# Attention scores from two float32r parts in place of three bf16 parts, with even and odd heads on the two halves of the array

### Which function is being tuned?

```python
def layer_a(x):                                    # x: 1 x 4096 x 256, 16 heads of 16
    q, k, v = rope(xn @ Wq.T), rope(xn @ Wk.T), xn @ Wv.T       # xn = layernorm(x)
    dot = einsum('bhqd,bhkd->bhqk', q, k) / sqrt(16)
    return einsum('bhqk,bhkd->bhqd', softmax(dot), v) @ Wu.T + bu
def layer_b(x):
    q, k, v = split(xn @ Wqkv + bqkv)
    attn = einsum('bhtd,bhsd->bhts', q, k) / sqrt(16) + rel_bias     # clipped distance 128, causal mask
    return einsum('bhts,bhsd->bhtd', softmax(attn), v) @ Wout + bout
x = x + layer_a(x);  x = x + ffn(layernorm(x))      # ffn: 8 experts, each takes its top 512 tokens
x = x + layer_b(x);  x = x + ffn(layernorm(x))      # hidden width 512, silu(W1 x) * (W3 x), W2
```

### Which lines change?

Queries and keys are rounded to float32r for a first part, and the rest is rounded to float32r for a second. Three products of parts (high-high, and the two of high and low) and two rows for the shift make 50 contraction rows. Even heads of a group of four lie on SBUF partitions 0 to 49 and odd heads on 64 to 113, so that scores of even heads run on one 64-row half of the array and those of odd heads on the other. ScalarE casts once and VectorE subtracts once per chunk; the second cast and GpSimd's third subtraction are gone. The parts take eight bytes a value in DRAM and not six; they are loaded with the same number of copies per key chunk and two more per query block. Near the diagonal of layer b the banks are cut in another way, and the band is added in ten pieces per query block and not eight. `find_shift` is changed in the same way (left out here).

```diff
@@ -18,11 +18,14 @@
 EPS = 1e-5
 MASKED = -1e30
 
-TERMS = ((0, 0), (0, 1), (0, 2), (1, 0), (1, 1), (2, 0))
-RUNS = (((0, 0, 1), (1, 0, 1), (2, 0, 1), (3, 1, 1), (4, 1, 1), (5, 2, 1)),
-        ((0, 0, 3), (3, 0, 2), (5, 0, 1)))
-ROWS = len(TERMS) * HD
-SHIFTS = 3
+SHIFTS = 2
+SHIFT_ROW = 2 * HD
+LAST_TERM = SHIFT_ROW + SHIFTS
+RUNS = (((0, 0, 1), (HD, 0, 1), (LAST_TERM, 1, 1)),
+        ((0, 0, 2), (LAST_TERM, 0, 1)))
+ROWS = LAST_TERM + HD
+HALF = 64
+PAIRS = GROUP // 2
 KEYS = 8
 SAFE_SCORE = 40.0
 SAFE_BIAS = 20.0
...
@@ -156,9 +160,9 @@
         qk = S.sb("qk", [P, 2, 4, QW])
         square = S.sb("square", [P, 4, QW], BF16)
         heads = S.sb("heads", [P, HEADS], BF16)
-        parts = [S.sb(f"part{i}", [P, 2, 4, QW], BF16) for i in range(3)]
+        parts = [S.sb(f"part{i}", [P, 2, 4, QW], F32R) for i in range(2)]
         v = S.sb("v", [P, 2, VT, HEADS, 2 * HD])
-        zero = S.sb("zero", [SHIFTS * HEADS, N], BF16)
+        zero = S.sb("zero", [SHIFTS * HEADS, N])
         top = S.sb("top", [HEADS, steps, 2])
         most = S.sb("most", [HEADS, 2])
         lane_flag, all_flag = S.sb("lane_flag", [P, 1]), S.sb("all_flag", [P, 1])
@@ -203,12 +207,12 @@
             sp.wait_ge(shift_zero, 1)
             sp.dma_start(shift_dram.rearrange("s h n -> (s h) n"), zero[:, :]).then_inc(shift_stored, 16)
             def store_parts(c):
-                for i, done in enumerate((highs, mids, lows)):
+                for i, done in enumerate((highs, lows)):
                     sp.wait_ge(done, c + 1)
                     for m in range(4):
                         half = slice(m // 2 * (HD // 2), (m // 2 + 1) * (HD // 2))
                         sp.dma_start(qk_dram[1 - m % 2, i, half, :, c * QW:(c + 1) * QW].rearrange("i h n -> h i n"),
-                                     parts[i][:, c % 2, m, :]).then_inc(stored[c % 2], 16)
+                                     parts[i][:, c % 2, m, :].bitcast(F32)).then_inc(stored[c % 2], 16)
 
             for c in range(steps):
                 sp.wait_ge(v_taken, 2 * (c + 1))
...
@@ -295,15 +299,10 @@
 
                 b = c % 2
                 if c >= 2:
-                    act.wait_ge(stored[b], 16 * 12 * (c // 2))
+                    act.wait_ge(stored[b], 16 * 8 * (c // 2))
                     act.wait_ge(lows, c - 1)
                 act.wait_ge(rot, c + 1)
                 nc.scalar.copy(parts[0][:, b], qk[:, b]).then_inc(highs, 1)
-
-            def mid(c):
-
-                act.wait_ge(rests, c + 1)
-                nc.scalar.copy(parts[1][:, c % 2], qk[:, c % 2]).then_inc(mids, 1)
 
             act.wait_ge(ready, 3)
             root(0)
@@ -334,8 +333,6 @@
                 if c >= 1:
                     act.wait_ge(norms, c)
                 nc.scalar.activation(square[:, :, :], qk[:, b], ACT.Square).then_inc(squared, 1)
-                if c >= 1:
-                    mid(c - 1)
                 if rope:
                     if c >= 2:
                         act.wait_ge(v_stored[b], 16 * (c // 2))
...
@@ -377,9 +365,6 @@
                         last = nc.gpsimd.tensor_tensor(prod[:, 2 * i + 1], qk[:, b, 2:4, :],
                                                        table[:, b:b + 1, :].to_broadcast([P, 2, QW]), ALU.mult)
                     last.then_inc(odd_products, 1)
-                if c >= 1:
-                    third(c - 1)
-            third(steps - 1)
             pool.wait_ge(lane_flags, 1)
             nc.gpsimd.partition_all_reduce(all_flag[:, :], lane_flag[:, :], P, RMAX).then_inc(flag, 1)
 
@@ -411,13 +396,14 @@
                                                    rstd[:, b, t:t + 1], ALU.subtract, ALU.mult)
                 last.then_inc(xn_ready, 1)
 
-            def rest(c):
+            def low(c):
 
                 b = c % 2
                 dve.wait_ge(highs, c + 1)
                 dve.wait_ge(rot, c + 1)
-                dve.wait_ge(squared, c + 1)
-                nc.vector.tensor_tensor(qk[:, b], qk[:, b], parts[0][:, b], ALU.subtract).then_inc(rests, 1)
+                if c >= 2:
+                    dve.wait_ge(stored[b], 16 * 8 * (c // 2))
+                nc.vector.tensor_tensor(parts[1][:, b], qk[:, b], parts[0][:, b].bitcast(F32), ALU.subtract).then_inc(lows, 1)
 
             def highest(c):
                 dve.wait_ge(norms, c + 1)
...
@@ -487,18 +473,30 @@
                 dve.wait_ge(band_masked, 1)
 
 
-def load_keys(sp, k_split, qk_dram, heads, cols, loaded):
-
-    for at, part, parts in RUNS[0]:
-        sp.dma_start(k_split[at * HD:(at + parts) * HD, :, cols],
-                     qk_dram[0, part:part + parts, :, heads, cols].rearrange("s i h n -> (s i) h n")).then_inc(loaded, 16)
-
-
-def load_queries(sp, q_split, qk_dram, heads, cols, loaded):
-
-    for at, part, parts in RUNS[1]:
-        sp.dma_start(q_split[at * HD:(at + parts) * HD],
-                     qk_dram[1, part:part + parts, :, heads, cols].rearrange("s i h n -> (s i) h n")).then_inc(loaded, 16)
+def load_keys(sp, k_split, qk_dram, g, cols, loaded):
+
+    for odd in range(2):
+        for at, part, parts in RUNS[0]:
+            sp.dma_start(k_split[odd * HALF + at:odd * HALF + at + parts * HD, :, cols].bitcast(F32),
+                         qk_dram[0, part:part + parts, :, g * GROUP + odd:(g + 1) * GROUP:2, cols]
+                         .rearrange("s i h n -> (s i) h n")).then_inc(loaded, 16)
+
+
+def load_queries(sp, q_split, qk_dram, g, cols, loaded):
+
+    for odd in range(2):
+        for at, part, parts in RUNS[1]:
+            sp.dma_start(q_split[odd * HALF + at:odd * HALF + at + parts * HD].bitcast(F32),
+                         qk_dram[1, part:part + parts, :, g * GROUP + odd:(g + 1) * GROUP:2, cols]
+                         .rearrange("s i h n -> (s i) h n")).then_inc(loaded, 16)
+
+
+KEY_LOADS, QUERY_LOADS = 2 * len(RUNS[0]), 2 * len(RUNS[1])
+
+
+def head_rows(h, rows):
+
+    return slice(h % 2 * HALF, h % 2 * HALF + rows)
 
 
 def find_shift(nc, name, qk_dram, shift_dram, needs_shift, band, causal):
...
@@ -642,12 +639,9 @@
         if causal:
 
             k, w = R * q + 1, QW - P
-            banks += [(s, [(k, j, P, w, 0), (k, GROUP - 1, (j + 1) * P, P, w)]) for j in range(GROUP - 1)]
-
-            k = R * q + 2
-            banks += [(s, [(k, 2 * j + i, 2 * P, 2 * P, i * 2 * P) for i in range(2)]) for j in range(2)]
-            banks += [(s, [(k + 1, h, 3 * P, P, h * P) for h in range(GROUP)])]
-            keys += [R * q + 1, R * q + 2, R * q + 3]
+            banks += [(s, [(k, h, P, w, 0), (k + 2, h, 3 * P, P, w)]) for h in range(GROUP)]
+            banks += [(s, [(k + 1, j + 2 * i, 2 * P, 2 * P, i * 2 * P) for i in range(2)]) for j in range(2)]
+            keys += [k, k + 2, k + 1]
         for k in keys:
             tiles.append((s, k, [(b, p) for b in range(first, len(banks)) for p in banks[b][1] if p[0] == k]))
     trips, at = [], 0
...
@@ -724,8 +718,8 @@
 
     with ExitStack() as ctx:
         S = Scope(nc, ctx, name)
-        k_split = S.sb("k_split", [ROWS + SHIFTS, GROUP, N], BF16)
-        q_split = S.sb("q_split", [ROWS + SHIFTS, 2, GROUP, QW], BF16)
+        k_split = S.sb("k_split", [HALF + ROWS, PAIRS, N], F32R)
+        q_split = S.sb("q_split", [HALF + ROWS, 2, PAIRS, QW], F32R)
         values = S.sb("values", [P, KT, VW])
         probs = [S.sb(f"probs{i}", [P, TRIPS[i % DEPTH] * QW]) for i in range(PROBS)]
         out_sb = S.sb("out_sb", [P, 2, QW])
...
@@ -754,15 +747,17 @@
         @block.sync
         def _(sp):
             def load_chunk(g, c):
-                load_keys(sp, k_split, qk_dram, heads(g), slice(c * KEYS * P, (c + 1) * KEYS * P), keys_here[c])
+                load_keys(sp, k_split, qk_dram, g, slice(c * KEYS * P, (c + 1) * KEYS * P), keys_here[c])
                 tiles_c = slice(c * KEYS, (c + 1) * KEYS)
                 sp.dma_start(values[:, tiles_c, :], v_dram[:, tiles_c, g * VW:(g + 1) * VW]).then_inc(keys_here[c], 16)
 
             def load_block(n):
                 g, s = divmod(n, QC)
                 cols = slice(block_of(s) * QW, (block_of(s) + 1) * QW)
-                load_queries(sp, q_split[:, s % 2], qk_dram, heads(g), cols, queries_here[s % 2])
-                sp.dma_start(q_split[ROWS:ROWS + SHIFTS, s % 2], shift_dram[:, heads(g), cols]).then_inc(queries_here[s % 2], 16)
+                load_queries(sp, q_split[:, s % 2], qk_dram, g, cols, queries_here[s % 2])
+                for odd in range(2):
+                    sp.dma_start(q_split[odd * HALF + SHIFT_ROW:odd * HALF + LAST_TERM, s % 2].bitcast(F32),
+                                 shift_dram[:, g * GROUP + odd:(g + 1) * GROUP:2, cols]).then_inc(queries_here[s % 2], 16)
 
             load_block(0)
             for c in load_order:
@@ -818,8 +813,9 @@
                             pe.wait_ge(keys_here[first_of_chunk[bank]], (g + 1) * (16 * key_dmas))
                         for k, h, lo, w, at in pieces:
                             at += (bank - first) * QW
```

(62 more changed lines are left out.)

### What did one profiled run look like?

The page is one execution under the profiler, slowest core; times in us unless marked ns, Lnnn a source line. Parts: engine busy times, 40 slices in busy tenths (PEclk is TensorE's granted clock), DMA queues, the critical chain, the costliest instruction groups (busy, mean ns, idle before and its releaser), DMA issues. The chain is left out here.

```text
span 4305.1 us, 61281 instructions
## 1 busy us (share of the span) xinstructions
PE 3814.3 (89%) x22296; PEld 1211.3 (28%) x22296; DVE 1056.6 (25%) x2014; ACT 3163.4 (73%) x3018; POOL 365.0 (8%) x217
## 2 busy tenths in 40 slices
PE   6499999999999999999985496699899898996398
PEld 3222222222222222222223263322222222223154
DVE  6700000000000000000006533512313214126632
ACT  3399999999999999999981012589899898994011
POOL 4500000000000000000001142200000000001033
PEclk8799999999999999999997698899999999998699
DMA  4520003000030001100003244531211213003133
GB/s 148 148 50 13 12 8 63 13 7 13 13 56 14 13 9 36 38 12 8 16 6 122 64 111 118 174 57 34 61 26 32 51 26 69 13 18 110 59 83 82
DMA packets 181623, 216.37 MB, mean 50 GB/s; under 512 B 23248, under 2 KB 147536, under 8 KB 179024
## 3 DMA queue, kind: packets, MB, share of 16 engines
q1 hardware_dynamic: 169008, 195.28, 17.3%
q0 software_dynamic: 12288, 16.79, 2.2%
HBM read 127.04 MB, written 67.90 MB: 45 GB/s over the span
## 5 line engine op out<-in xcount | busy, mean ns | idle before, releaser
L840 ACT ACTIVATE a_probs<-a_scores 128x1024 f32<-128x1024 f32 (+1 forms) x1756 | 1920.1, 1172 | 113.0 <-PE a_scores L821 92.2
L821 PE MATMUL a_scores<-a_q_split,a_k_split 99*128 99x512 bf16 x4096 | 1066.2, 383 | 37.0 <-DMA a_values<-values 27.9
L801 PE MATMUL a_sums<-a_probs,a_values 128*32 128x512 f32 x8192 | 1093.1, 606 | 1.8 <-DVE a_out_sb L862 1.1
L840 ACT ACTIVATE b_probs<-b_scores 128x1024 f32<-128x1024 f32 (+1 forms) x908 | 988.8, 1174 | 93.9 <-DVE b_scores L876 51.1
L821 PEld LDWEIGHTS a_scores<-a_q_split,a_k_split 99*128 99x128 bf16 x4096 | 317.2, 98 | 1138.7 <-ACT a_probs L840 609.5
L821 PE MATMUL b_scores<-b_q_split,b_k_split 99*128 99x512 bf16 (+3 forms) x2368 | 567.0, 365 | 72.7 <-DMA b_values<-values 35.9
L801 PE MATMUL b_sums<-b_probs,b_values 128*32 128x512 f32 (+3 forms) x4736 | 573.0, 562 | 3.1 <-ACT b_probs L840 2.1
L862 DVE COPY a_out_sb<-a_sums 128x512 f32<-128x512 f32 x32 | 22.1, 692 | 1901.8 <-PE a_sums L801 1901.8
L876 DVE TENSOR_TENSOR b_scores<-b_scores,b_band 128x256 f32<-128x256 f32 (+1 forms) x496 | 179.3, 431 | 757.3 <-PE b_scores L821 737.7
L821 PEld LDWEIGHTS b_scores<-b_q_split,b_k_split 99*128 99x128 bf16 x2368 | 180.2, 98 | 618.3 <-ACT b_probs L840 320.5
L801 PEld LDWEIGHTS a_sums<-a_probs,a_values 128*32 128x32 f32 x8192 | 161.9, 108 | 441.3 <-issue 420.4
(11 more groups left out here) (321 smaller groups left out, 2184.6 us busy)
## 6 DMA issues: line engine op xcount, KB each, us to landing
qk_parts<-a_part SPq DMA_DIRECT2D x96, 128.0 KB, 2.5
a_k_split<-qk_parts SPq DMA_DIRECT2D x96, 128.0 KB, 4.5
a_w<-in_w SPq DMA_DIRECT2D x24, 512.0 KB, 5.3
qk_parts<-b_part SPq DMA_DIRECT2D x96, 128.0 KB, 2.5
b_k_split<-qk_parts SPq DMA_DIRECT2D x96, 128.0 KB, 4.6
b_w<-in_w SPq DMA_DIRECT2D x24, 512.0 KB, 5.0
a_X<-in_x SPq DMA_DIRECT2D x16, 512.0 KB, 7.8
values<-a_v SPq DMA_DIRECT2D x8, 1024.0 KB, 4.3
```

The costliest lines, as they stand in the source:

```text
L801: last = nc.tensor.matmul(sums[h * 2 * HD:(h + 1) * 2 * HD, lo:lo + w], values[:, k, h * 2 * HD:(h + 1) * 2 * HD], probs[trip % PROBS][:, ...
L821: last = nc.tensor.matmul(scores[t % DEPTH][:, at:at + w], k_split[:, h, k * P:(k + 1) * P], q_split[:, s % 2, h, lo:lo + w], start=True, ...
L840: nc.scalar.activation(probs[t % PROBS][:, 0:n * QW], scores[t % DEPTH][:, 0:n * QW], ACT.Exp).then_inc(exp_done, 1)
```

### How long did it take before?

| | |
|---|---|
| time, median of 3 runs | 4305.21 us (4301.67 to 4310.63) |
| the profiled execution, span | 4305.1 us |
| PE (matmul) busy | 3814.3 us, 89% |
| ACT busy | 3163.4 us, 73% |
| DVE busy | 1056.6 us, 25% |
| POOL busy | 365.0 us, 8% |
| DMA, mean | 50 GB/s |
| attention of layer a | 219 to 2249 us |
| attention of layer b | 2809 to 3914 us |

### What was expected?

Attention was taken as nearly full on both TensorE and ScalarE, then bound by ScalarE alone. Terms -75 - 35 - 15 - 10 - 10 = -145, 10 given back for larger transfers: 4305 - 135 = 4170 us, range 4115 to 4300.

### Faster or slower?

The kernel now needs 5.6% less time.

The changed kernel takes 4063.82 us (median of 4 runs, 4061.55 to 4065.7) against 4304.53 us: a ratio of 0.9437, 95% interval 0.9423 to 0.945.

What follows compares the result with a forecast made beforehand.

Steps and rivals of the forecast that it cites:

- Side by side, even with slower weight loads: Attention scores: matmuls on different 64-row halves overlap, shortening scores on PE even where float32r weights load more slowly.
- The score matmuls keep their number: Attention: the change leaves the count of score matmuls as it was.
- two float32 passes: Attention: a float32r stream may be as slow as one of float32's two passes, 606 against 383 ns.
- The overlap of the four heads on their 32 columns: Attention's value matmuls, cited as precedent for overlapping scores: 8192 of 606 ns in 1093 us of busy time.
- the forecast's two values for float32r: Score matmuls: per column as fast as bf16 (383 ns) or as slow as one float32 pass (606 ns).
- The exponentials do not change, so only ScalarE's idle time can be won: Attention: winnable waits are 92 us for layer a's scores, 51 for band additions, 33 for layer b's scores.
- Then ScalarE alone bounds attention: Attention after overlap: about -75 us in layer a, -35 in layer b, where two more band additions per query block stay.
- only the end shortens, 5 us: Projection a: ACT waits for the rotation each step, untouched by the cast, so only the end shortens, some 5 us.
- Projection b: 30 us forecast: Projection b: 15 us from the cast, another 10 from VectorE's subtraction, some 5 from the end.
- Both terms: Projection b: ScalarE's second cast gone, 8 x 1.9 = 15 us; DVE's 4.19 us subtraction, perhaps slowed by GpSimd's, another 10.
- gave back 10 us: Transfers of parts, eight bytes a value instead of six: 10 us of the summed gain of 145 returned.
- The other side: Attention: float32r at float32-pass rate, no overlap; some 6,000 score matmuls cost 0.22 us more each, about 5600 us; slower 0.15.

Runs made afterwards that it cites:

- the run across both halves: Changed kernel, but each score matmul reads partitions 0 to 113, both halves at once, rows 50 to 63 zero, so none runs beside another: 4516.1 us.

### Why the forecast had the direction right and the size wrong

**The cause of the gain.** 204 of the 241 us come from the two attention stages, 24 from the projection of layer a, 14 from the stretch up to layer b's attention. In attention the kernel was bound by TensorE, at 0.49 us a bank (the scores of one head for 128 keys and 512 queries; four score matmuls 0.97 us, their value matmuls 1.00 us). With even and odd heads on two halves of the array pairs of score matmuls run side by side, the four take 0.66 us, and in layer a the bound is, but for some 15 us, ScalarE's own pace of 0.448 us a bank. Three things show it:

- With the value matmuls shortened in the kernel before, and nothing else changed, attention of layer a fell from 2028 to 1875 us and layer b's from 1103 to 1022, the whole to 4073.5 us.
- Of the two ingredients, only running side by side paid. Attention of layer a, all at or near the full clock:

| us | one matmul at a time | pairs side by side |
|---|---|---|
| bf16 | 2057 (50 rows); 2028 (99 rows, the kernel before) | 1874 (50 rows) |
| float32r | 2189 (114 rows) | 1889 (50 rows, the change) |

- Two float32r parts without overlap made the kernel 212 us slower than before (4516.1 us, with 11 us in it for setting the rows between the halves to zero); 50 rows in place of 99 gave nothing (4320.0 us).

**"Side by side, even with slower weight loads": right.** The forecast took the rate of float32r as open. The streams are not slow (a lone one 0.23 to 0.24 us a matmul after the first, bf16 0.22 us), the weight loads are (187 against 98 ns), and a pair takes 0.34 us, where bf16 pairs can take 0.23. In the trace of the changed kernel the two matmuls of a pair start 3 to 4 ns apart.

What the forecast took as given about the matmuls stands in the traces. "The score matmuls keep their number": 4096 in layer a before and after, one for each bank. The "two float32 passes": a value matmul, written once a bank in the kernel, is two instructions in the trace (8192 for the 4096 banks). The overlap of the four heads on their 32 columns: in the kernel before, of the eight instructions of a group four start 6 to 7 ns apart (from 1501.02 us on in one group) and the other four after them in the same way (from 1501.47 us on), so that four passes side by side took 0.45 us from start to start. And of the forecast's two values for float32r the one near bf16 was right: a lone float32r matmul (the run across both halves) lasted 423 ns from start to end, against 383 for bf16 and 606 for a float32 pass.

**"The exponentials do not change, so only ScalarE's idle time can be won": this step failed, and it is most of the error.** In layer a 75 us were forecast and 139 came. The idle time did fall by 78 us (113.0 to 35.4), but the busy time fell too, by 58 us (1920.1 to 1861.6). An exponential of 1024 elements lasts about 1.03 us alone; when the next one has its scores ready, it starts 0.90 us after, inside the last 0.13 us of the one before. Whenever PE was late, ScalarE lost the gap that the profile lists as idle and that overlap, which it lists as busy. In layer a that was so for 580 of the exponentials before and for 22 after; 580 x 0.13 = 75 us of overlap were lost before. In layer b it was the same on a smaller scale: 35 us forecast, 65 came, 40 of them idle time (93.9 to 53.5) and 21 busy time (988.8 to 967.6). The two falls in busy time are 79 of the 106 us that the forecast lacked.

**"Then ScalarE alone bounds attention": nearly so in layer a, not in layer b.** With the same two halves and a still faster PE (bf16 parts) layer a's attention took 1874 us in place of 1889, and layer b's 1006 in place of 1039. In layer b the waits for band additions did not stay in the way, as the forecast had it: they fell from 51.1 to 27.5 us with the change and to 8.2 with bf16 parts. How much the other cut of the banks near the diagonal has in this was not tested by itself.

**Projection a, "only the end shortens, 5 us": wrong, 24 us came.** The forecast looked for GpSimd's third subtraction beside VectorE's subtraction in layer b, and not in layer a, where it ran beside the rotation: it began at 100.81 us for 4.06 us, VectorE's rotation instruction at 100.88 us, and that took 5.08 us in place of 1.22 (the kernel before, engine by engine):

```profile
100.81 4.06 POOL L356 TENSOR_TENSOR a_part<-a_qk,a_part 128x2048 bf16<-128x2048 f32 x1
```

```profile
100.88 5.08 DVE L458 TENSOR_TENSOR a_qk<-a_prod 128x1024 f32<-128x1024 f32 x1 [2.24 <-POOL a_prod L377]
105.88 1.21 DVE L459 TENSOR_TENSOR a_qk<-a_prod 128x1024 f32<-128x1024 f32 x1
```

This lay in the chain of seven of the eight steps, so a step took 21.7 us and now takes 17.8 where no load is late. Seven times 3.86 us are 27; VectorE's last instruction of the stage even came 33.5 us earlier (204.15 to 170.61 us), but from there to its first of attention it then waited 13.6 us in place of 5.1; why is open. With only that subtraction put back on GpSimd the instruction took 5.07 us again and attention of layer a started at 218.3 us (194.9 without, 219.2 before). In length, the slow instruction is its usual 1.22 us plus 3.86 of the 4.06 us of GpSimd's beside it.

**Projection b: 30 us forecast, 14 came.** Both terms are there in a step in the middle: the second cast is gone, VectorE's subtraction fell from 4.19 to 2.29 us, and a step from 15.1 to 12.15 us. But only some of the steps had those 15.1 us: the last ones took 12.15 and 10.9 us already, so that from the first chunk's cast to the last one's the kernel gained 13 us (97.4 to 84.2) and not 25. The end, forecast 5 us shorter, gained 1 us: after the last work of the projection the wait for the first scores rose from 29.9 to 35.1 us. With bf16 parts, of half the bytes, it was 29.7 us, which points to the larger transfers; in layer a attention also started 8.5 us earlier with them (186.4 against 194.9 us). So the larger transfers did cost something; how much against the six bytes a value of the kernel before, for which the forecast gave back 10 us, was not measured.

**The other side**, a float32r stream at the float32 rate with no overlap (5600 us), did not come about. With all float32r scores one after another on one half, though, the granted clock stood at 0.50 during attention of layer a and the kernel took 7036 us (one run). The forecast spoke of the rate of the stream and not of the clock, so that the change stayed clear of this outcome is in part luck.

### What carries over to other kernels?

When two engines look equally full, ask which one waits in the middle of its steady pattern; relieving the other by 16% (1.97 to 1.66 us for four banks) uncovered this one's back-to-back pace, and that pace, read from undisturbed neighbours in the trace of the kernel before (0.90 us for 1024 elements), and not the listed busy time (1920 us), is the floor to forecast with: 4096 banks x 0.448 us = 1835 us (an estimate from these starts), against 1874 to 1889 us measured once PE was out of the way. Work taken from GpSimd can be worth more than its own chain, where a VectorE instruction ran beside it: compare one instruction's length with that of its twin (5.08 and 1.21 us on neighbouring lines). Packing fewer rows paid here only where the matmuls really started together (50 rows in bf16: 4320.0 us one after another, 4005.7 us in pairs 3 ns apart; 99 rows 4304.5 us).

### What did the runs show of the hardware?

- A float32r matmul of 512 columns was one instruction (4096 for 4096 banks, where the value matmuls in float32 are 8192) and streamed about as fast as bf16: 0.23 to 0.24 us from start to start (after the first of a group) at the full clock, where bf16 took 0.22, and 0.427 us at the granted clock of 0.50. Its weight load of 128 columns took 187 ns, like float32's 194 (the experts' in the kernel before), and not bf16's 98. The trace lists the float32r loads as f32.
- Three arrangements with PE always busy were granted different clocks: float32r on 50 rows one after another 0.50 (PE busy 998 of 1000 us), float32r on 114 rows 0.99, bf16 on 50 rows 0.97. Before its attention the first of them had been granted 0.78 (100 to 180 us, PE busy 47 of 80 us), and from 180 us on 0.50; the other two had 0.78 there as well and rose to 1.00 (260 to 400 us). Each is one run. Why the first did not rise was not settled.
- In bf16 the number of contraction rows made no difference to a matmul's time: with 99 and with 50 rows they start 0.22 us apart.
